# Filler matmuls at the experts' entry, a root moved to ScalarE and a reordered copy loop in a two-layer vision kernel

## The chip, the cores and the metric

The kernel runs on one core of a Trainium2 chip (trn2). The metric is the device time of one launch in microseconds. The core has TensorE (PE; its weight loads are shown apart, as PEld), VectorE (DVE), ScalarE (ACT), GpSimd (POOL) and SyncE (SP), whose queue here only issues transfers; ScalarE and GpSimd issue transfers too.

## The reference, cut to what matters

A small vision tower over 16 images: patches are embedded, a class token is put ahead of the 64 patch tokens, and two layers follow. What the change touches is the last part, a mixture of 64 experts over 16·65 = 1040 tokens with two experts for each token, and the dense layer behind it:

```python
combine = jnp.zeros((T, E), x.dtype).at[jnp.arange(T)[:, None], idx].set(w)
eh = jax.nn.silu(jnp.einsum('td,edf->tef', h, W1) + b1)
eo = jnp.einsum('tef,efd->ted', eh, W2) + b2
moe = jnp.einsum('te,ted->td', combine, eo)
shared = (jax.nn.silu(h @ Ws1 + bs1) @ Ws2 + bs2) * SHARED_SCALE
hmoe = (moe + shared).reshape(B, S, D)
f = _ln(hmoe, ffln_g, ffln_b)
f = jax.nn.silu(f @ Wf1 + bf1) @ Wf2 + bf2
return x + hmoe + f
```

`_ln` is a layer norm with gain and bias, D = 128, the hidden width is 512, all in float32.

## The kernel before, in words

Each engine has its own program, written out by hand; semaphores (`s["..."]`) order them. An engine runs its program in the order of the code.

**Experts.** The 2080 pairs of token and expert are sorted by expert and cut into blocks of at most 128 pairs of one expert. A block costs TensorE a `first(j)` (four matmuls, 128x128 times 128x128 columns, float32; the trace has two records for each) and a `second(j)` (four more). Between them VectorE adds the bias (`biased`, line 1643) and ScalarE applies silu (`squash`, line 1153); behind `second` ScalarE copies the result out of PSUM (`leave`, line 1149) and GpSimd scatters its rows to DRAM (line 1882). TensorE runs `first(b)` and then `second(b-2)`, so a squash has about a block's time to be done. SyncE loads 512 KB of weights for each block into eight buffers (`w_in`).

The first 16 blocks (`PEEL * U`) are unrolled, the others are in a hardware loop of eight blocks a trip (`Fori`); 48 blocks run with these inputs. During the unrolled blocks the sorted token rows still arrive: GpSimd gathers them in 17 pieces of 128 rows (line 1877, semaphores `g_in`), and TensorE transposes piece c in `turn(c)` (line 798), two pieces ahead of the block. `first` also reads its starting column into a register with a load from SBUF (`pe.value_load(offs...)`) before its matmuls. After block 8 a second table (`tabp`) is made, from which GpSimd gets the addresses of the scatters.

In the loop, ScalarE's step for block j is `squash(j)`, then the copy of the scatter addresses of block j-2 (`ixs`, line 1172), then `leave(j-2)`. The copy into `ixs` and `ysb` waits until the scatter that used that place before, eight blocks earlier, has landed (`yr_out`).

**Tail.** When all scatters have landed, SyncE and ScalarE read the rows back in four groups of 1, 2, 3 and 3 pieces of 128 tokens (`TAIL`). For each group VectorE adds the two experts' rows (`combine`, line 1715) and makes mean and variance and the inverse root by four polynomial steps (`moments`, lines 1727 to 1743); ScalarE normalises (`normalise`, line 1198), TensorE transposes (`turn_back`, line 883), ScalarE applies gain and bias (line 1207), TensorE makes the hidden layer (`last_hidden`, line 894), ScalarE its silu (line 1213), TensorE the output (`last_outputs`, line 906), VectorE adds the residual (`finish`, line 1751), and SyncE writes. Ahead of `turn_back(0)` TensorE runs `keep_warm(7, 16)`: 16 float32 matmuls of constants that nobody reads (line 457).

Of the kernel before, what the change touches and what calls it, by code (L numbers as in the profile page):

```python
# [22 lines left out]
NC = NI // CI  # L23
# [156 lines left out]
def build(nc, a, out):  # L180
# [6 lines left out]
    with ctx:  # L187
# [51 lines left out]
        def col(k):  # L239
            return small[:, k:k + 1]  # L240
# [210 lines left out]
        def _(pe):  # L451
# [340 lines left out]
            keep_warm(3, 2)  # L792
# [27 lines left out]
            turn(0)  # L820
            turn(1)
            for b in range(PEEL * U):
                pe.wait_ge(s[f"w_in{b % U}"], 16 * (b // U + 1))
# [102 lines left out]
        def _(act):  # L926
# [238 lines left out]
            with act.Fori(PEEL, act_trips) as it:  # L1165
                for j in range(U):
                    act.wait_ge(s["hps"], it * U + (j + 1))
                    squash(j)
                    k = (j - 2) % U
                    act.wait_ge(s["y_ps"], it * U + (j - 1 + U))  # L1170
                    act.wait_ge(s[f"yr_out{k % RING}"], it * (16 * U // RING) + 16 * ((j - 2 - U) // RING + 1))
                    nc.scalar.activation(ixs[:, k:k + 1], tabp[:, bass.ds(it * U + (j - 2), 1)], ACT.Copy)
                    leave(k, ysb)
# [9 lines left out]

            act.wait_ge(s["cmbs"], 1)
# [3 lines left out]
            for c, (lo, hi) in enumerate(TAIL):  # L1188
                for g, end, r in even(lo, hi):
                    src = yrow_dram[N + 128 * g:N + 128 * (end - 1) + r].rearrange("(g p) d -> p g d", p=r)  # L1190
                    act.dma_start(yl[0:r, NG + g:NG + end, :], src).then_inc(s[f"yl_in{c}"], 16)

# [9 lines left out]
            for c, (lo, hi) in enumerate(TAIL):  # L1202
                cols_c = slice(128 * lo, min(N, 128 * hi))
                if c < len(TAIL) - 1:
                    normalise(c)
                act.wait_ge(s["xf_ps"], c + 1)
                nc.scalar.activation(ff[:, cols_c], PS[:, c % 2, 0:cols_c.stop - cols_c.start], ACT.Identity,  # L1207
                                     scale=col(GF), bias=col(BF)).then_inc(s["ffs"], 1)
# [7 lines left out]
        def _(dve):  # L1216
# [491 lines left out]
            def combine(c):  # L1708
# [3 lines left out]
                for k in range(2):  # L1712
# [4 lines left out]
                    if k == 0:  # L1717
                        link(last)
                last.then_inc(s["hms"], 1)

            def moments(c):

                lo, hi = TAIL[c]
                r = 128
# [6 lines left out]
                link(last)  # L1731
# [23 lines left out]
            for c in range(len(TAIL)):  # L1755
                combine(c)
                moments(c)
                if c >= 2:
                    finish(c - 2)
# [161 lines left out]
```

## Time and profile before

| | |
|---|---|
| median of 3 runs | 284.35 us (284.28 to 285.11) |
| the profiled execution's own time | 287.19 us |
| its span in the trace | 285.3 us |
| TensorE busy | 254.7 us (89% of the span) |
| VectorE busy | 169.3 us (59%) |
| ScalarE busy | 130.2 us (46%) |
| GpSimd busy | 131.7 us (46%) |
| mean granted clock of TensorE | 0.946 of full |

The profiled execution took 287.19 us, 1.9 us of which lie around the span of 285.3 us. Times in the trace count from the span's start. "Granted clock" is the share of full speed that TensorE was given in a stretch: 1.00 is 2.4 GHz, 0.50 is 1.2 GHz. A value between means that the level changed within the stretch. A trace line such as `150.71 1.15 PE L804 MATMUL ... x8 [0.57 <-issue]` gives start, length, engine, line of the kernel, operation, tiles, shapes and count, and in brackets how long the engine was idle before and what ended that; "issue" is time in which it waited for nothing that the profile shows.

### The profile page before, as it was taken

Reading aid. Unit: us, or ns where it says so; the run is one execution under the profiler, and the core shown is the slowest. Engines: PE = TensorE matmul, PEld = TensorE weight load, DVE = VectorE, ACT = ScalarE, POOL = GpSimd, SP = SyncE. Lnnn points to the kernel's source line nnn. Section 1 sums busy time; section 2 is a strip of 40 time slices with the busy share of each in tenths; the row PEclk is TensorE's granted clock in tenths of the full one; section 3 lists DMA queues with packets and bytes.
Section 4 is the critical chain, followed back from the end, with each engine's and each line's share of the span. In section 5 each row is a group of like instructions: output and inputs, shape, how many; then the busy total and the mean of one; then the engine's idle time right before and its main releaser. Section 6 shows DMA issues by size and latency. Waiting matters only on the chain.

```text
span 285.3 us, 5531 instructions
## 1 busy us (share of the span) xinstructions
PE 254.7 (89%) x1665; PEld 215.4 (75%) x1667; DVE 169.3 (59%) x464; ACT 130.2 (46%) x330; POOL 131.7 (46%) x150
## 2 busy tenths in 40 slices
PE   8968877769899979978886999999999999996895
PEld 8946555557788854565565998999999999984774
DVE  2577798258496466897973596843333333148810
ACT  5241976853245451453311374444444444504552
POOL 0006940877997000158046662766666555511200
PEclk9997999998799999997796699999999999999799
DMA  7860000000000000011768777788989994031001
GB/s 258 294 250 1 0 1 0 0 2 1 0 0 2 0 2 1 0 34 49 233 223 284 246 230 267 240 286 295 317 299 328 311 315 158 20 112 50 9 20 47
DMA packets 17502, 36.99 MB, mean 130 GB/s; under 512 B 2879, under 2 KB 9414, under 8 KB 17226
## 3 DMA queue, kind: packets, MB, share of 16 engines
q1 hardware_dynamic: 13706, 32.99, 34.6%
q0 software_dynamic: 2080, 2.15, 2.5%
q10 hardware_dynamic: 1696, 1.61, 1.7%
q8 instruction: 10, 0.16, 0.2%
q14 instruction: 10, 0.08, 0.1%
HBM read 34.06 MB, written 4.74 MB: 136 GB/s over the span
## 4 chain that ended last, share of the span: by engine, by line
PE 67%; DVE 15%; ACT 8%; DMA 4%; issue 3%; POOL 2%; DVEq 0%; POOLq 0%; ACTq 0%
PE PS L811 15%; PE PS L804 15%; PE PS L457 5%; PE PS L906 3%; PE PS L602 3%; PE PS L614 2%; PE PS L894 2%; DMA R<-moe_rows,tabd 2%; PE PS L671 1%; PE PS L485 1%; PE PS L683 1%; PE PS L678 1%; PE PS L468 1%; PE PS L685 1%; PE PS L631 1%
## 5 line engine op out<-in xcount | busy, mean ns | idle before, releaser
L1643 DVE TENSOR_TENSOR R<-PS,b1blk 128x512 f32<-128x512 f32 x48 | 33.1, 690 | 41.7 <-PE PS L804 39.1
L804 PE MATMUL PS<-R 128*128 x384 | 54.0, 286 | 1.7 <-issue 1.7
L1153 ACT ACTIVATE R<-R 128x512 f32<-128x512 f32 x48 | 30.2, 630 | 53.0 <-DVE R L1643 53.0
L811 PE MATMUL PS<-R 128*128 128x128 f32 x384 | 51.4, 279 | 0.0
L804 PEld LDWEIGHTS PS<-R 128*128 128x128 f32 x384 | 49.3, 201 | 2.8 <-issue 2.7
L811 PEld LDWEIGHTS PS<-R 128*128 128x128 f32 x384 | 47.7, 196 | 0.0
L1882 POOL DMA_INDIRECT moe_out_rows<-R,ixs x32 | 31.4, 981 | 20.4 <-ACT R L1149 13.9
L1877 POOL DMA_INDIRECT R<-moe_rows,tabd x17 | 17.1, 1008 | 18.0 <-DVE tabd L1620 11.2
L457 PE MATMUL PS<-cst 128*128 128x256 f32 x82 | 22.9, 421 | 0.0
L1882 POOL DMA_INDIRECT moe_out_rows<-R,tabp x16 | 16.3, 1016 | 12.9 <-DVE tabp L1655 6.6
L1849 POOL TENSOR_TENSOR R<-R 128x1024 f32<-128x1024 f32 x8 | 20.5, 2604 | 0.1
L457 PEld LDWEIGHTS PS<-cst 128*128 128x128 f32 x82 | 16.9, 215 | 2.7 <-issue 0.4
L1796 POOL TENSOR_TENSOR R<-cst,R 128x1088 f32<-128x1088 f32 x2 | 4.0, 2012 | 23.1 <-DVE R L1281 23.1
L1149 ACT ACTIVATE R<-PS 128x128 f32<-128x128 f32 x48 | 12.4, 258 | 0.9 <-PE PS L811 0.9
L1326 DVE TENSOR_TENSOR RF<-PS,RF 128x260 f32<-128x260 f32 x12 | 5.1, 428 | 10.4 <-ACT RF L974 10.4
L1053 ACT ACTIVATE R<-PS,small 128x256 f32<-128x256 f32 x16 | 6.7, 470 | 9.9 <-PE PS L602 9.9
L894 PE MATMUL PS<-RF 128*128 128x128 f32 (+3 forms) x32 | 9.1, 435 | 2.0 <-ACT RF L1207 2.0
L906 PE MATMUL PS<-RF,R 128*128 128x128 f32 (+1 forms) x72 | 10.7, 295 | 0.1
L906 PEld LDWEIGHTS PS<-RF,R 128*128 128x128 f32 (+1 forms) x72 | 9.6, 193 | 1.5 <-ACT R L1213 0.6
L1902 POOL TENSOR_TENSOR R<-R 128x256 f32<-128x256 f32 (+3 forms) x5 | 3.3, 672 | 15.7 <-DVE R L1715 15.7
L1861 POOL TENSOR_SCALAR R<-R,lnv 65x128 f32<-65x128 f32 x4 | 2.9, 733 | 16.5 <-ACT R L1072 11.8
L1637 DVE TENSOR_SCALAR R<-PS,small 128x128 f32<-128x128 f32 (+1 forms) x17 | 6.7, 397 | 5.8 <-PE PS L798 5.6
(355 smaller groups left out, 511.6 us busy)
## 6 DMA issues: line engine op xcount, KB each, us to landing
R<-in_experts_w SPq DMA_DIRECT2D x48, 512.0 KB, 4.8
R<-in_L_ffn_W SPq DMA_DIRECT2D x2, 1024.0 KB, 6.1
R<-in_patches SPq DMA_DIRECT2D x2, 512.0 KB, 5.9
cst<-in_constants SPq DMA_DIRECT2D x1, 725.0 KB, 8.5
moe_rows<-R SPq DMA_DIRECT2D x1, 520.0 KB
residual_rows<-R SPq DMA_DIRECT2D x1, 520.0 KB
R<-in_tok_weights ACTq DMA_DIRECT2D x1, 512.0 KB, 4.2
RF<-in_L_ffn_Wf SPq DMA_DIRECT2D x2, 256.0 KB, 3.6
```

The lines of the kernel that those rows point to most:

```text
L457: mm(PS[:, bank, at:at + width], src[:, 0:128], src[:, 0:width], start=True, stop=True)
L602: last = mm(PS[:, e % 2, c * SL:(c + 1) * SL], w1a[:, e, c * 128:(c + 1) * 128], exT[:, e].rearrange("p b k -> p (b k)"), start=True, stop ...
L804: last = mm(PS[:, j % RING, c * CAP:(c + 1) * CAP], ring[j][:, c * 128:(c + 1) * 128], xTs[:, bass.ds(begin, CAP)], start=True, stop=True)
L811: last = mm(PS[:, 4 + j % RING, 128:256], hs[:, j % RING, c * CAP:(c + 1) * CAP], ring[j][:, F1 + c * D:F1 + (c + 1) * D], start=c == 0, s ...
L894: mm(PS[:, 2 + f, 0:cols_c.stop - cols_c.start], wf1[:, f * 128:(f + 1) * 128], ff[:, cols_c], start=True, stop=True)\
L906: last = mm(PS[0:rows(g), 6 + c % 2, at], fs[:, f, gc(g)], wf2[:, f, :], start=f == 0, stop=f == 3)
L1149: nc.scalar.activation(to[:, j, :], PS[:, 4 + j % RING, 128:256], ACT.Copy).then_inc(s["ysbs"], 1)
L1153: nc.scalar.activation(hs[:, j % RING, :], hpre[:, j % RING, :], ACT.Silu).then_inc(s["hss"], 1)
L1643: v.tensor_tensor(hpre[:, j % RING, :].rearrange("p (c q) -> p c q", c=4), PS[:, j % RING, :].rearrange("p (c q) -> p c q", c=4), bias, AL ...
L1849: p.tensor_tensor(prod[:, PB * q_:PB * q_ + PB, :], spread(uf[:, q_, :], 1, PB), vf[:, 0:PB, :], ALU.mult)\
L1877: pool.indirect_dma_start(out=xg[0:n, c, :], out_offset=None, in_=xrow_dram, in_offset=bass.IndirectOffsetOnAxis(ap=tabd[0:n, c:c + 1], ax ...
L1882: pool.indirect_dma_start(out=yrow_dram, out_offset=bass.IndirectOffsetOnAxis(ap=index, axis=0), in_=rows_from[:, j, :], in_offset=None, b ...
```

## The change

Four edits of code order, no edit of what is computed:

- **Fillers.** One more `keep_warm` matmul ahead of the experts, and a new `fill(bank, n)`: n matmuls of a 128x128 tile of ones with itself in bfloat16, into a PSUM bank whose content is overwritten later. Five stand behind `turn(0)`, four behind `turn(1)` and four at the head of each of blocks 1 to 4, which is behind the transposes `turn(2)` to `turn(5)`.
- **Loop.** ScalarE's step is now `ixs`, `leave(j-2)`, then `squash(j)`.
- **Tail, group 0.** The inverse root is made by ScalarE (Ln, Exp), with a table load before it (behind the copies of `cmbT`) and one after it; VectorE normalises group 0 (`first_rows`, in the middle of `combine(1)`) and applies gain and bias (`first_columns`).

```diff
-            keep_warm(3, 2)
+            keep_warm(3, 3)
+            def fill(bank, n):
+                for _ in range(n):
+                    mm(PS[:, bank, 0:128], ones_b[:, 0:128], ones_b[:, 0:128], start=True, stop=True)
...
             turn(0)
+            fill(0, 5)
             turn(1)
+            fill(0, 4)
             for b in range(PEEL * U):
+                if 1 <= b < 5:
+                    fill(b % RING, 4)
...
             with act.Fori(PEEL, act_trips) as it:
                 for j in range(U):
+                    k = (j - 2) % U
+                    act.wait_ge(s[f"yr_out{k % RING}"], it * (16 * U // RING) + 16 * ((j - 2 - U) // RING + 1))
+                    nc.scalar.activation(ixs[:, k:k + 1], tabp[:, bass.ds(it * U + (j - 2), 1)], ACT.Copy)
+                    act.wait_ge(s["y_ps"], it * U + (j - 1 + U))
+                    leave(k, ysb)
                     act.wait_ge(s["hps"], it * U + (j + 1))
                     squash(j)
-                    k = (j - 2) % U
-                    act.wait_ge(s["y_ps"], it * U + (j - 1 + U))
-                    act.wait_ge(s[f"yr_out{k % RING}"], it * (16 * U // RING) + 16 * ((j - 2 - U) // RING + 1))
-                    nc.scalar.activation(ixs[:, k:k + 1], tabp[:, bass.ds(it * U + (j - 2), 1)], ACT.Copy)
-                    leave(k, ysb)
...
+            nc.scalar.preload_act_table_set("natural_log_exp_and_others")
             act.wait_ge(s["cmbs"], 1)
...
+            act.wait_ge(s["nrm"], 1)
+            lo, hi = TAIL[0]
+            link(nc.scalar.activation(nw[:, 1, lo:hi], mv6[:, lo:hi, 1], ACT.Ln, bias=vec(V_EPS)))
+            nc.scalar.activation(nw[:, 1, lo:hi], nw[:, 1, lo:hi], ACT.Exp, scale=-0.5).then_inc(s["sdv"], 1)
+            nc.scalar.preload_act_table_set("silu_and_others")
...
+            def first_rows():
+                lo, hi = TAIL[0]
+                dve.wait_ge(s["sdv"], 3 * NC + 1)
+                for g in range(lo, hi):
+                    last = v.tensor_scalar(xf[:, g, :], base2[:, g, :], mv6[:, g, 0:1], nw[:, 1, g:g + 1],
+                                           ALU.subtract, ALU.mult)
+                last.then_inc(s["xfs"], 1)
+            def first_columns():
+                lo, hi = TAIL[0]
+                dve.wait_ge(s["xf_ps"], 1)
+                v.tensor_scalar(ff[:, 128 * lo:128 * hi], PS[:, 0, 0:128 * (hi - lo)], col(GF), col(BF), ALU.mult, ALU.add)\
+                    .then_inc(s["ffs"], 1)
...
-            for c in range(len(TAIL)):
+            combine(0)
+            spreads(0).then_inc(s["nrm"], 1)
+            combine(1, first_rows)
+            first_columns()
+            moments(1)
+            for c in range(2, len(TAIL)):
                 combine(c)
                 moments(c)
-                if c >= 2:
-                    finish(c - 2)
+                finish(c - 2)
```

TensorE's queue at the entry to the experts, before (L798 is `turn`, TENSOR_LOAD with the rows behind it the register load of `first`, L804 its matmuls):

```order
L457 MATMUL PS<-cst 128x256 x2
L816 TENSOR_LOAD trips
L816 ISA x2
L798 MATMUL PS<-cst,R 128x128 x2
L802 TENSOR_LOAD offs
L802 ISA x2
L804 ISA
L804 MATMUL PS<-R 128x128 x4
```

and with the change (L803 is `turn`, L797 the fillers, L807 the register load, L809 `first`):

```order
L457 MATMUL PS<-cst 128x256 x3
L821 TENSOR_LOAD trips
L821 ISA x2
L803 MATMUL PS<-cst,R 128x128
L797 MATMUL PS<-ones_b 128x128 x5
L803 MATMUL PS<-cst,R 128x128
L797 MATMUL PS<-ones_b 128x128 x4
L807 TENSOR_LOAD offs
L807 ISA x2
L809 ISA
L809 MATMUL PS<-R 128x128 x4
```

Each group of fillers stands between a transpose and the register load of the next `first`.

ScalarE's queue in the loop, before (L1153 is the silu, L1172 the address copy, L1149 the copy out of PSUM):

```order
L1153 ACTIVATE R<-R 128x512 [waits hps]
L1170 REGISTER_ALU
L1171 REGISTER_ALU [waits y_ps]
L1172 ISA [waits yr_out0]
L1172 ACTIVATE ixs<-tabp 128x1
L1149 ACTIVATE R<-PS 128x128
```

and with the change (L1178, L1158 and L1162 are the same three operations):

```order
L1178 ISA [waits yr_out0]
L1178 ACTIVATE ixs<-tabp 128x1
L1179 REGISTER_ALU
L1158 ACTIVATE R<-PS 128x128 [waits y_ps]
L1181 REGISTER_ALU
L1162 ACTIVATE R<-R 128x512 [waits hps]
```

The silu now stands behind the waits for the scatter's landing and for `second` of two blocks before.

## Rows read from the trace of the kernel before

**Rows 1.** The page, part 4: the chain that ended last, by engine

```profile
PE 67%; DVE 15%; ACT 8%; DMA 4%; issue 3%; POOL 2%; DVEq 0%; POOLq 0%; ACTq 0%
```

**Rows 2.** Timeline of TensorE, first blocks: start, length, engine, line, operation [idle before]

```profile
150.71 1.15 PE L804 MATMUL PS<-R 128*128 x8 [0.57 <-issue]
...
155.71 0.48 PE L798 MATMUL PS<-cst,R 128*128 128x128 f32 x1 [0.76 <-DMA R<-moe_rows,tabd]
...
156.56 2.07 PE L804 MATMUL PS<-R 128*128 x8 [0.38 <-issue]
...
160.35 1.91 PE L804 MATMUL PS<-R 128*128 x8
...
163.21 1.06 PE L804 MATMUL PS<-R 128*128 x8
```

**Rows 3.** Stretches: length, busy PE, PEld, DVE, ACT, POOL, granted clock, DMA share, GB/s

```profile
152.00:152.50 0.50, 0.41 (x1) 0.14 (x1) 0.50 (x1) 0.00 (x0) 0.20 (x2) 0.63 0.91 328
...
156.00:159.00 3.00, 2.62 (x12) 2.44 (x12) 1.54 (x4) 0.34 (x1) 1.91 (x2) 0.50 1.03 353
159.00:162.00 3.00, 3.00 (x16) 3.00 (x15) 1.59 (x4) 1.68 (x5) 2.00 (x2) 0.50 0.43 134
...
162.00:162.50 0.50, 0.50 (x5) 0.50 (x4) 0.20 (x1) 0.00 (x0) 0.32 (x1) 0.63 0.64 115
```

**Rows 4.** Timeline: sixteen-bit matmuls of 88 columns, eighteen back to back

```profile
172.77 1.18 PE L835 MATMUL PS<-R 128*128 128x88 f16 x18
```

**Rows 5.** Timeline where the loop begins: GpSimd, TensorE

```profile
190.76 0.98 POOL L1882 DMA_INDIRECT moe_out_rows<-R,tabp  x1 [1.35 <-DMA moe_out_rows<-R,tabp]
...
192.50 1.06 PE L811 MATMUL PS<-R 128*128 128x128 f32 x8
```

**Rows 6.** A group of the page (idle time last); timeline and chain of the loop's end

```profile
L804 PE MATMUL PS<-R 128*128 x384 | 54.0, 286 | 1.7 <-issue 1.7
...
244.31 2.86 PE L811 MATMUL PS<-R 128*128 128x128 f32 x24
...
245.33 0.63 ACT L1153 ACTIVATE R<-R 128x512 f32<-128x512 f32 x1 [0.90 <-DVE R L1643]
...
245.96 0.26 ACT L1149 ACTIVATE R<-PS 128x128 f32<-128x128 f32 x1
...
249.61 3.33 DMA moe_out_rows<-R,ixs
```

**Rows 7.** Timeline of the tail, groups 0 and 1

```profile
251.02 7.17 PE L457 MATMUL PS<-cst 128*128 128x256 f32 x32
...
255.22 0.74 DVE L1715 SCALAR_TENSOR_TENSOR R<-R,wts 128x128 f32<-128x128 f32 x2 [3.54 <-DMA R<-moe_out_rows]
...
258.83 0.33 PE L883 MATMUL PS<-cst,R 128*128 128x128 f32 x1 [0.63 <-ACT R L1198]
...
259.45 0.49 DVE L1727 BATCH_NORM_STATS2 st<-R 128x6 f32<-128x128 f32 x2
...
261.84 0.16 DVE L1743 SCALAR_TENSOR_TENSOR nw<-mv,nw 128x2 f32<-128x2 f32 x1
```

**Rows 8.** Group of ScalarE's instructions: count, busy us, mean ns, idle before

```profile
L1101 ACT ACT_TABLE_LOAD x1 | 1.3, 1283 | 0.0
```

**Rows 9.** The tail later: two stretches (columns as in rows 3), then the timeline

```profile
264.50:265.00 0.50, 0.50 (x4) 0.42 (x3) 0.43 (x4) 0.20 (x1) 0.28 (x1) 0.77 0.00 0
...
268.00:268.50 0.50, 0.50 (x6) 0.50 (x5) 0.47 (x3) 0.50 (x3) 0.00 (x0) 0.81 0.00 0
...
264.06 3.12 PE L894 MATMUL PS<-RF 128*128 128x256 f32 x8 [0.66 <-ACT RF L1207]
...
271.10 0.16 DVE L1743 SCALAR_TENSOR_TENSOR nw<-mv,nw 128x3 f32<-128x3 f32 x1
...
272.02 1.25 ACT L1198 ACTIVATE R<-R,nw 128x128 f32<-128x128 f32 x3
...
273.18 1.48 ACT L1213 ACTIVATE R<-PS,small 128x384 f32<-128x384 f32 x3
```

More of the change, by code:

```diff
@@ L1203, in _ @@
                 cols_c = slice(128 * lo, min(N, 128 * hi))
[L1204 to L1208, printed above, removed]
+                if c:
+                    if c < len(TAIL) - 1:
+                        normalise(c)
+                    act.wait_ge(s["xf_ps"], c + 1)
+                    nc.scalar.activation(ff[:, cols_c], PS[:, c % 2, 0:cols_c.stop - cols_c.start], ACT.Identity,
+                                         scale=col(GF), bias=col(BF)).then_inc(s["ffs"], 1)
                 for f in range(4):
@@ L1706, in _, with combine @@
             link(last)
-            def combine(c):
+            def combine(c, between=None):
                 lo, hi = TAIL[c]
@@ L1718, in combine, with spreads @@
                         link(last)
+                        if between:
+                            between()
                 last.then_inc(s["hms"], 1)
-            def moments(c):
+            def spreads(c):
                 lo, hi = TAIL[c]
-                r = 128
                 dve.wait_ge(s["hms"], c + 1)
@@ L1730, in moments @@
                     last = v.bn_aggr(mv6[0:rows(g), g, :], st6[0:rows(g), g, :])
-                link(last)
+                return last
+            def first_rows():
[10 more added lines that the diff above has]
+                    .then_inc(s["ffs"], 1)
+            def moments(c):
+                lo, hi = TAIL[c]
+                r = 128
+                link(spreads(c))
                 half, y, w, off = [nw[0:r, k, lo:hi] for k in range(4)]
```

## The prediction

> **What bounds the kernel now.** I read the chain of waits first: TensorE holds 67% of it and VectorE 15% [rows 1]. So an edit pays where it makes TensorE's queue shorter or faster, or in the tail, where VectorE is on the chain. Then I went along TensorE's timeline at the place of each edit.
>
> *Entry to the experts.* The eight matmul records of `first(0)` took 1.15 us, those of `first(2)` 2.07 [rows 2]. The stretches say why: the granted clock fell at about 152.1 (0.63 within 152.0 to 152.5), stayed at 0.50, and rose at about 162.3 [rows 3]. That is the lower level, 1.2 GHz, for 10.2 us. Before the fall TensorE had stood idle between its transposes and ahead of `first(0)` (0.57) [rows 2]; in the spell it had holes still (2.62 busy of 3 us from 156 to 159), and the clock came back only when it had been busy without a hole (3.00 of 3 us from 159 to 162). The reader is to see also that not all of the spell costs: `turn(3)` at 155.71 was released by a gather [rows 2], which comes no sooner from a faster TensorE. What counts is the slow work from 156.56 to 162.3.
>
> *Loop.* TensorE ran without a hole to 247.17: 24 records from 244.31 in 2.86 us, with the pipeline's end 0.11 us each, and `first` lost 1.7 us over all 48 blocks, most of it in the first three [rows 6]. In the slow spell `first(2)`, `second(0)` and the transpose behind them, 17 records, took 160.35 - 156.56 = 3.79 us, 0.22 each [rows 2]. ScalarE waits 0.90 us a block for VectorE, so it has room [rows 6].
>
> *Tail.* `turn_back(0)` started at 258.83, released by ScalarE [rows 7]. The 32 filler records of `keep_warm(7, 16)` had ended only at 251.02 + 7.17 = 258.19. So whatever makes group 0 ready sooner can pull TensorE ahead by 0.64 us at most.
>
> **The sum is made against the profiled execution** (span 285.3, own time 287.19). The runs' median 284.35 is 2.84 below its own time; I carry the differences over unchanged. What a measurement of this kernel can tell from no change is about 0.3%, 0.85 us: below 283.5 is faster, above 285.2 slower.
>
> **Part 1, fillers.** A filler is not in the trace. Below it lie the sixteen-bit matmuls of 88 columns, 1.18 / 18 = 0.066 us each with the pipeline's end in it [rows 4]; above it a float32 record of 128 columns, 0.11 at full and 0.22 at half clock. I take 0.06 and 0.11, nearest to the sixteen-bit row: 0.24 us for four at full clock, 0.43 at half. The extra `keep_warm` (two records, 0.43 to 0.45 us) and the first nine fillers lie in the waits for gathers 0 and 1 and for the register load; 0.57 us of idle time before `first(0)` covers the last four [rows 2]. Uncovered they would cost 0.45 + 0.5 us, but even so `turn(3)` waits for its gather and takes it all back: behind it the clock of the gathers counts, not TensorE's. Hence nothing.
>
> From 155.71 on, with the change:
> - `first(2)` waits for its register load, which now stands behind four fillers. Bounds 0 and 0.44; I take 0.2, four pairs of instructions at the 0.06 of rows 4: start 156.8 for 156.56.
> - The clock. Of the two holes around 155.7, the fillers close the one ahead of `first(2)` (0.38) [rows 2]; then `first(2)`, `second(0)` and so on follow without one. The tail's low spell, with TensorE dense in it, lasted from 264.7 to 268.2, a third of this one [rows 9]. I expect the level to rise one such step earlier, near 159.0 (a third of the spell, 3.4 us, ahead of 162.3).
> - 156.8 to 159.0 at half clock: 2.2 / 0.22 = 10 of the 16 records of `first(2)` and `second(0)`. The other six 0.66, transpose 0.11, four fillers 0.24: `first(3)` at 160.0. Sixteen records 1.78, transpose and fillers 0.35: `first(4)` at 162.1, before 163.21 [rows 2].
>
> So -1.1 us, held through the loop, because TensorE has no hole in it. The fillers at blocks 3 and 4 are paid in this sum (0.48); nothing hides them.
>
> **Part 2, loop order.** GpSimd waited for the landing of block 6's scatter until just ahead of 190.76 [rows 5]. `leave(14)` waits for the same landing, and the silu of block 16 now stands behind it: with 0.26 and 0.63 for the two [rows 6] it would end about 191.5, and `second(16)` wants it at 192.50 [rows 5]. Cover 1.0 us, price nothing. In steady state the silu starts some 0.3 us later and has a block's time: nothing.
>
> At the end it costs. `second(45)` ends near 245.4; `leave(45)` then goes first, and the silu of block 47 starts at about 245.6 and not at 245.33 [rows 6]. Its end, 245.96, was just when the weights for `second(47)` were taken (16 records after 244.31, 246.1). So TensorE's last block ends +0.25 later (bounds 0 and 0.3, the copy's length). The scatters come sooner: `leave(45)` at 245.45 for 245.96, and with GpSimd's three scatters back to back the last landing, 249.61 + 3.33 = 252.94 [rows 6], is 0.5 earlier. That moves VectorE's start of the tail to 254.7 from 255.22 [rows 7].
>
> **Part 3, tail.** Group 0 without the polynomial: two combine operations 0.74 and statistics 0.5 [rows 7] end about 256.0; Ln and Exp of one column, which the trace lacks, cost less than a silu of 512 columns, 0.63 each, so the root is there by 257.3; and `first_rows`, one VectorE operation of 128 columns, costs about what one of `combine` does, 0.37. So the rows are ready by 257.7 at the latest. But TensorE's filler now ends at 258.19 + 0.25 = 258.45. `turn_back(0)` starts at 258.5 for 258.83: -0.3, not the 1.6 that the removed chain suggests. VectorE, whose `first_columns` (again 0.37) stands ahead of `moments(1)`, waits for that transpose: 258.5 + 0.33 + 0.04 + 0.37 = 259.25 for its start of `moments(1)`, before 259.45 [rows 7]. So the inverse root of group 1, at 262.0 before (261.84 + 0.16), comes 0.2 sooner; I take 0.15 (bounds 0 and 0.4). The two table loads, 1.28 each [rows 8], fall in ScalarE's idle time: the first in 249.5 to 252.9, the second behind Exp, over by 258.6, with the silu wanted near 259.8.
>
> *The tail's clock.* It fell at about 264.7 [rows 9], behind a stretch where TensorE waited: the group's hidden layer began at 264.06, 0.66 us idle behind two transposes [rows 9]. If everything stands 1.1 + 0.15 earlier, that same point in time finds TensorE at dense work since 262.8; I expect no fall. The matmuls of group 1's hidden layer then take half their time, but VectorE's root for group 3, ready at 271.26 [rows 9], stays where it is but for the 0.15: ScalarE normalises group 3 for 1.25 us [rows 9] from 271.15 and goes on with the silus at 272.3, for 273.18 before [rows 9]. So 0.87 relative to the loop's end, of which 0.15 is counted: -0.72 more.
>
> **Sum of the likeliest case (A):** -1.1 - 0.15 - 0.72 = -1.97; 284.35 - 2.0 = 282.4 us.
>
> **A rule that speaks for another clock.** Before the fall at 152.1 TensorE ran transposes, and the clock fell in spite of them [rows 3]. The Trainium skill ("TensorE: Matmul & The Clock Gate", Part 4) says that transposes don't count as activity for the clock in the way that matmuls do. By that rule the fillers are the first activity that counts in those waits, and the level might hold throughout (case B). By the trace, which shows more idle time ahead of gather 3 than the fillers can fill, it falls.
>
> **The rivals.**
> - **A2:** the clock rises early, the tail's falls all the same. For it: the tail's fall hangs on where its holes lie against a moment that I know from one execution only. -1.1 - 0.15: 283.1 us.
> - **B, the clock holds at the entry:** `first(2)` and `second(0)` from 156.8 take 1.78, with 0.35 each time behind them; `first(4)` at 161.05, -2.2. With the tail's 0.87: 281.3 us. Against it: a fast `first(1)` only lengthens the 0.76 us of idle time ahead of `turn(3)` [rows 2], which has no filler in it.
> - **C, the fillers don't help:** the clock rises at 162.3 as before. `second(0)` ends 156.8 + 16 x 0.22 = 160.3, transpose and fillers at half clock 0.65, `first(3)` 160.95 to 162.6, `second(1)` to 163.5, 0.35 behind it, `first(4)` 163.85: +0.6. Less the tail's 0.15: 284.8 us. For it: from 152 to 156 the hole ahead of gather 3 stays, and nothing in the trace shows how much filling suffices.
> - **D, slower: ScalarE's silu gets stuck behind a scatter.** Place: the first trips of the loop, where a landing was only 1.0 us ahead of need (part 2). Each us of landing beyond that is a us of TensorE. It decides from a landing 1.0 + 2.0 = 3 us late; slower by 0.85 needs 3.9. Against it: the scatters start from `tabp`, which comes as much sooner as TensorE does. A stall of 4 us gives 285.4 us.
>
> **How the numbers follow.** A 0.38, A2 0.15, B 0.12, C 0.28, D 0.07. Faster: A, A2, B, less 0.03 for an A2 that lands short of 283.5: 0.62. Same: C and that rest, with D's smaller half: 0.31. Slower: 0.07, D's larger half and a C whose fillers cost their upper bounds. The range that leaves out 2 in 10 reaches from B's edge to C: 281.4 to 285.0.
>
> **What the profile after would show.** Part 1: a lower level that ends near 159; `first(4)` near 162.1; 16 filler records of about 0.06 to 0.11 us in blocks 1 to 4. Part 2: silu behind the copy, last scatter 0.5 us earlier, last `second` 0.25 later relative to the loop. Part 3: `turn_back(0)` right behind `keep_warm`, VectorE idle for a us ahead of `first_columns`; no lower level behind group 0. The prediction is wrong if the level at the entry ends where it did or never falls, if the tail still has its slow stretch, or if TensorE waits at block 16.

## The result and the profile after

| | changed kernel | kernel before |
|---|---|---|
| median, first comparison (20 runs each) | 284.52 us (282.41 to 292.21) | 286.71 us (284.28 to 289.97) |
| ratio, first comparison | 0.9932 [0.9906, 0.9958] | |
| median, second and later comparison (12 and 29 runs) | 284.78 us | 286.76 us |
| ratio, second comparison | 0.9936 [0.9893, 0.998] | |
| profiled execution: span | 284.4 us | 285.3 us |
| mean granted clock | 0.964 | 0.946 |

The change makes the kernel 0.7% faster by the ratio, 2.2 us between the medians of 20; forecast was 1.97 us. The time itself came out 2.1 us above the forecast of 282.4, since the 284.35 on which the sum was put was a low draw: no median of 20 to 35 runs of that kernel came out below 286.7. The medians are of all runs; the ratios leave out runs in the slower of two states that the kernel has whatever its edits. Both executions in the profiles are draws too, as the following rows show.

The chain by engine, of the page after. Against [rows 1] VectorE has 3 points more and DMA 2 fewer:

```profile
PE 68%; DVE 18%; ACT 7%; issue 3%; DMA 2%; POOL 1%; DVEq 0%; POOLq 0%; ACTq 0%
```

TensorE's timeline at the entry, which answers to [rows 2]. L803 is `turn`, L797 the filler, L809 `first`, L816 `second`:

```profile
150.71 0.44 PE L797 MATMUL PS<-ones_b 128*128 128x128 bf16 x5
152.00 0.39 PE L797 MATMUL PS<-ones_b 128*128 128x128 bf16 x4
152.72 1.15 PE L809 MATMUL PS<-R 128*128 x8 [0.33 <-issue]
155.31 0.33 PE L803 MATMUL PS<-cst,R 128*128 128x128 f32 x1 [1.43 <-DMA R<-moe_rows,tabd]
...
157.38 0.42 PE L803 MATMUL PS<-cst,R 128*128 128x128 f32 x1
157.60 0.63 PE L797 MATMUL PS<-ones_b 128*128 128x128 bf16 x4
158.02 2.02 PE L809 MATMUL PS<-R 128*128 x8
...
163.49 1.11 PE L809 MATMUL PS<-R 128*128 x8
```

The stretches around the low spell (columns as in [rows 3]):

```profile
156.50:157.00 0.50, 0.50 (x7) 0.50 (x6) 0.00 (x0) 0.00 (x0) 0.30 (x1) 0.95 1.04 344
157.00:160.00 3.00, 3.00 (x18) 2.94 (x17) 1.82 (x4) 0.63 (x1) 1.47 (x2) 0.50 0.97 347
160.30:160.80 0.50, 0.50 (x6) 0.50 (x6) 0.47 (x1) 0.00 (x0) 0.22 (x1) 0.94 1.07 339
```

Four fillers take 0.39 us at full clock and 0.63 at half. The lower level lies from 156.9 to 160.3, 3.4 us where it was 10.2. Yet `first(4)` starts at 163.49, not before the 163.21 of [rows 2]. The whole stage came later: `turn(0)` began at 150.58 against 148.75. Of these 1.83 us, 0.7 were there from 11 us on, and most of the rest arose in another low spell (139.9 to 146.7, where before had one half as long), in code that the change doesn't touch. From `turn(0)` on, `first(4)` took 12.91 us against 14.46.

Where the loop begins (answers to [rows 5]): GpSimd again waits for a landing. Block 16's silu (L1162) ends at 191.15 and its `second` (L816) starts at 192.84, so the silu is done 1.7 us ahead of need, where the sum had a cover of 1.0.

```profile
190.50 0.98 POOL L1926 DMA_INDIRECT moe_out_rows<-R,tabp  x1 [0.65 <-DMA moe_out_rows<-R,tabp]
190.53 0.62 ACT L1162 ACTIVATE R<-R 128x512 f32<-128x512 f32 x1
192.84 1.06 PE L816 MATMUL PS<-R 128*128 128x128 f32 x8
```

A group of the page, then the timeline of the loop's end (answer to [rows 6]). The copy (L1158) now stands ahead of the silu (L1162), the silu is what the last `second` waits for, and these 24 records take 3.10 us, not 2.86:

```profile
L809 PE MATMUL PS<-R 128*128 x384 | 52.5, 281 | 1.1 <-issue 1.1
...
244.65 3.10 PE L816 MATMUL PS<-R 128*128 128x128 f32 x24
245.75 0.28 ACT L1158 ACTIVATE R<-PS 128x128 f32<-128x128 f32 x1 [0.90 <-PE PS L816]
245.92 0.62 ACT L1162 ACTIVATE R<-R 128x512 f32<-128x512 f32 x1
246.59 0.97 PEld L816 LDWEIGHTS PS<-R 128*128 128x128 f32 x8 [0.18 <-ACT R L1162]
249.41 0.98 POOL L1926 DMA_INDIRECT moe_out_rows<-R,ixs  x1 [0.30 <-issue]
```

The tail (answer to [rows 7]). L1732 is `combine`, L1205 and L1206 are Ln and Exp on ScalarE, L1756 `first_rows`, L892 `turn_back`, L1764 `first_columns`, L1783 the last step of a root on VectorE:

```profile
251.60 7.17 PE L457 MATMUL PS<-cst 128*128 128x256 f32 x32
254.95 0.74 DVE L1732 SCALAR_TENSOR_TENSOR R<-R,wts 128x128 f32<-128x128 f32 x2 [2.69 <-DMA R<-moe_out_rows]
256.27 0.29 ACT L1205 ACTIVATE nw<-mv,cst 128x1 f32<-128x1 f32 x1 [5.17 <-DVE mv L1748]
256.60 0.20 ACT L1206 ACTIVATE nw<-nw 128x1 f32<-128x1 f32 x1
256.82 1.28 ACT L1207 ACT_TABLE_LOAD   x1
256.92 0.35 DVE L1756 TENSOR_SCALAR R<-R,mv,nw 128x128 f32<-128x128 f32 x1
258.61 0.27 PE L892 MATMUL PS<-cst,R 128*128 128x128 f32 x1
258.92 0.41 DVE L1764 TENSOR_SCALAR RF<-PS,small 128x128 f32<-128x128 f32 x1 [1.14 <-PE PS L892]
261.63 0.16 DVE L1783 SCALAR_TENSOR_TENSOR nw<-mv,nw 128x2 f32<-128x2 f32 x1
```

The reader is to see that group 0's rows are ready at 256.92 + 0.35 = 257.27 and that nothing takes them until TensorE's filler has run out 1.3 us later, and that VectorE, idle for 1.14 us, then begins group 1's statistics only behind that transpose.

The tail later (answer to [rows 9]): the level is full in both stretches, and ScalarE's last three silus start 272.24, where it was 273.18.

```profile
264.50:265.00 0.50, 0.50 (x4) 0.45 (x3) 0.40 (x4) 0.41 (x1) 0.07 (x1) 1.00 0.00 0
268.00:268.50 0.50, 0.23 (x3) 0.00 (x0) 0.47 (x3) 0.23 (x1) 0.21 (x1) 1.00 0.00 0
...
270.87 0.16 DVE L1783 SCALAR_TENSOR_TENSOR nw<-mv,nw 128x3 f32<-128x3 f32 x1
...
272.24 1.48 ACT L1230 ACTIVATE R<-PS,small 128x384 f32<-128x384 f32 x3
```

**Marks.** Absolute times of two executions can't be compared here, since each has its own low spells. So I measured each stage from a mark at its start: the entry from `turn(0)` to VectorE's bias addition (L1660) of block 4, the tail from that of block 47 (at 244.60 in the profile before, at 244.95 in that of the change). "Combine" is VectorE's first in the tail, "root" its last step for group 1, "finish" its last addition of all; "spell" is the low clock at the entry. "Low" is the mean low-clock time of a run, 2 x (1 - clock) x span; runs with over 30 us are left out of this mean.

| | entry | spell | combine | turn_back(0) | root | root to finish | low |
|---|---|---|---|---|---|---|---|
| before | 15.80 | 10.2 | 10.62 | 14.22 | 17.23 | 20.87 | 24.3 |
| changed | 14.06 | 3.4 | 10.00 | 13.66 | 16.68 | 20.14 | 21.0 |
| changed, again | 13.09 | none | 10.05 | 13.66 | 16.67 | 20.88 | 21.9 |
| fillers only | 15.05 | 3.4 | 10.36 | 13.95 | 16.97 | 20.14 | 21.2 |
| loop order only | 14.38 | 6.8 | 9.40 | 13.66 | 16.02 | 20.14 | 24.4 |
| tail only | 14.22 | 6.8 | 11.23 | 13.60 | 16.68 | 20.15 | 26.9 |
| loop order and tail | 15.80 | 10.2 | 9.55 | 13.66 | 16.68 | 20.14 | 26.0 |
| fillers and loop order | 14.35 | 3.4 | 9.81 | 13.66 | 16.43 | 20.15 | 20.4 |
| changed, `keep_warm(7, 13)` | 12.96 | none | 10.13 | 12.50 | 15.57 | 20.15 | 19.2 |
| changed, 18 more fillers | 13.30 | none | 8.83 | 13.66 | 16.68 | 20.88 | 19.1 |
| both of these | 13.05 | none | 8.86 | 12.37 | 15.38 | 20.14 | 18.2 |
| both, again | 13.53 | none | 8.92 | 12.37 | 15.38 | 20.14 | 19.9 |
| both, but no tail edit | 13.72 | none | 8.85 | 12.45 | 15.47 | 20.14 | 19.6 |
| both, `keep_warm(7, 10)` | 14.30 | none | 8.83 | 11.19 | 14.27 | 20.14 | 17.5 |

The table shows what no pair of profiles could. In the four kernels without fillers the spell at the entry lasted 6.8 or 10.2 us; in the five with the change's fillers 3.4 us or none; in the five with more of them there was none. The low-clock time of the runs falls in the same order: 24.3 to 26.9 us, 19.2 to 21.9, 17.5 to 19.9. The entry took 15.05, 13.90 and 13.58 us on the mean of the three groups, one execution for each kernel.

### The profile page after: what moved, and what is told of

The parts are those of the page before. It is cut to its first block, busy times and chain, and to the rows that moved or that the text cites. A ratio compares the mean times of both kernels' runs of the same rounds, so it can differ in the third digit from the quotient of the medians.

```text
span 284.4 us, 5558 instructions
## 1 busy us (share of the span) xinstructions
PE 253.5 (89%) x1693; PEld 214.7 (75%) x1694; DVE 168.8 (59%) x457; ACT 132.5 (47%) x332; POOL 132.4 (47%) x150
## 4 chain that ended last, share of the span: by engine, by line
PE 68%; DVE 18%; ACT 7%; issue 3%; DMA 2%; POOL 1%; DVEq 0%; POOLq 0%; ACTq 0%
PE PS L809 15%; PE PS L816 15%; PE PS L457 7%; PE PS L602 3%; PE PS L614 2%; PE PS L915 2%; DMA R<-moe_rows,tabd 2%; PE PS L671 2%; PE PS L485 1%; PE PS L683 1%; PE PS L776 1%; PE PS L678 1%; DVE R L1433 1%; PE PS L468 1%; PE PS L685 1%
## 5 line engine op out<-in xcount | busy, mean ns | idle before, releaser
L1660 DVE TENSOR_TENSOR R<-PS,b1blk 128x512 f32<-128x512 f32 x48 | 33.1, 690 | 40.2 <-PE PS L809 39.7
L809 PE MATMUL PS<-R 128*128 x384 | 52.5, 281 | 1.1 <-issue 1.1
L816 PE MATMUL PS<-R 128*128 128x128 f32 x384 | 50.9, 276 | 0.0
L809 PEld LDWEIGHTS PS<-R 128*128 128x128 f32 x384 | 47.7, 195 | 1.8 <-issue 1.6
L816 PEld LDWEIGHTS PS<-R 128*128 128x128 f32 x384 | 47.0, 193 | 0.2 <-ACT R L1162 0.2
L1162 ACT ACTIVATE R<-R 128x512 f32<-128x512 f32 x48 | 30.0, 624 | 22.7 <-DVE R L1660 22.7
L1158 ACT ACTIVATE R<-PS 128x128 f32<-128x128 f32 x48 | 13.1, 273 | 29.0 <-PE PS L816 29.0
L915 PEld LDWEIGHTS PS<-RF,R 128*128 128x128 f32 (+1 forms) x72 | 8.9, 180 | 2.1 <-ACT R L1230 1.3
L1448 DVE TENSOR_REDUCE kern<-R 128x8 f32<-128x1024 f32 (+1 forms) x8 | 9.8, 1225 | 0.0
```

What stands on the lines that cost most here:

```text
L809: last = mm(PS[:, j % RING, c * CAP:(c + 1) * CAP], ring[j][:, c * 128:(c + 1) * 128], xTs[:, bass.ds(begin, CAP)], start=True, stop=True)
L816: last = mm(PS[:, 4 + j % RING, 128:256], hs[:, j % RING, c * CAP:(c + 1) * CAP], ring[j][:, F1 + c * D:F1 + (c + 1) * D], start=c == 0, s ...
L915: last = mm(PS[0:rows(g), 6 + c % 2, at], fs[:, f, gc(g)], wf2[:, f, :], start=f == 0, stop=f == 3)
L1158: nc.scalar.activation(to[:, j, :], PS[:, 4 + j % RING, 128:256], ACT.Copy).then_inc(s["ysbs"], 1)
L1162: nc.scalar.activation(hs[:, j % RING, :], hpre[:, j % RING, :], ACT.Silu).then_inc(s["hss"], 1)
L1448: return v.tensor_reduce(kern[:, lo:hi], prod[:, lo:hi, :], AX, ALU.add)
```

## The experiments

The ratios of the first four are to 35 runs of before (286.91 us), of the next four to 27 (287.01), of the last four to 29 (286.76). The first eight ran on one chip, the last four on another.

**1. Fillers alone.** The change's first two hunks, the rest as before:

```diff
-            keep_warm(3, 2)
+            keep_warm(3, 3)
...
+            fill(0, 5)
             turn(1)
+            fill(0, 4)
             for b in range(PEEL * U):
+                if 1 <= b < 5:
+                    fill(b % RING, 4)
```

> The kernel before with the fillers alone (the third keep_warm matmul and the 25 fillers). Theory 1, the fillers shorten the slow spell at the experts' entry by one step of 3.4 us: first(4) stands 1.1 to 1.5 us nearer to turn(0) than before (before 14.5 us, from 148.75 to 163.21), and the time is 1.1 us (0.4%) below the kernel before; if the tail's slow stretch goes too, up to 1.9 us. Rival, the gain of the whole change comes from ScalarE's order and the tail, and the fillers only cost their 0.5 us at blocks 3 and 4: same or up to 0.6 us slower.

285.78 us, ratio 0.9961 [0.9925, 0.9997]: 1.1 us less, as the term -1.1 said, with an interval from 0.1 to 2.2 us. The low-clock time fell from 24.3 to 21.2 us. In its one profile `first(4)` stood 13.90 us behind `turn(0)`, 0.56 nearer than before and not 1.1 to 1.5. Its profiled execution had a 10.2 us spell ahead of the entry, so only distances within a stage are read from it.

**2. Loop order alone.** Only this hunk:

```diff
+                    k = (j - 2) % U
...
+                    leave(k, ysb)
                     act.wait_ge(s["hps"], it * U + (j + 1))
                     squash(j)
-                    k = (j - 2) % U
...
-                    leave(k, ysb)
```

> The kernel before with ScalarE's loop order alone. Theory 1: the last second() ends 0.25 us later relative to the loop's last first(), the last scatter lands 0.5 us sooner, and as the tail was gated by VectorE's chain from that landing, the root of group 1 comes 0.3 to 0.5 us sooner: 0 to -0.5 us in all, too little to tell from nothing. Rival, the silu gets stuck behind a scatter's landing in the first trips: TensorE waits at blocks 16 to 20 and the time is 1 us or more above before.

284.60 us, ratio 0.9941 [0.9908, 0.9974]. That is 2.3 us less where 0 to 0.5 was expected: by itself it gains about as much as the whole change, with no less low-clock time (24.4). The marks don't explain all of it. Its tail, VectorE: the root lies 1.2 us nearer to block 47's bias (243.51 in this execution) than before. Of that, 0.53 is the last scatter's earlier issue (4.47 behind the bias for 5.00), which the order brings; the other 0.69 is that the rows were there 4.93 us behind that issue and not 5.62, which differs between executions of one order (4.93 to 5.67 in the six with this order and without the additional fillers of 7).

```profile
252.91 0.74 DVE L1715 SCALAR_TENSOR_TENSOR R<-R,wts 128x128 f32<-128x128 f32 x2 [2.09 <-DMA R<-moe_out_rows]
...
259.53 0.16 DVE L1743 SCALAR_TENSOR_TENSOR nw<-mv,nw 128x2 f32<-128x2 f32 x1
```

Its entry, TensorE: without one filler, nearly the same distance from `turn(0)` (149.03) to `first(4)`, 13.03 us, as the changed kernel's 12.91; in 3, without a filler too, it was 12.88.

```profile
156.75 2.07 PE L804 MATMUL PS<-R 128*128 x8 [0.38 <-issue]
...
162.06 1.06 PE L804 MATMUL PS<-R 128*128 x8
```

So one pair of profiles couldn't show what the fillers do; the runs' low-clock time and the groups under the table do.

**3. Tail edit alone, 4. loop order and tail edit.** The hunks behind the loop, without the fillers, in 4 with the hunk of 2; of VectorE's part:

```diff
-            for c in range(len(TAIL)):
+            combine(0)
+            spreads(0).then_inc(s["nrm"], 1)
+            combine(1, first_rows)
+            first_columns()
+            moments(1)
+            for c in range(2, len(TAIL)):
```

> The kernel before with group 0's root on ScalarE and its normalisation on VectorE alone. Theory 1: turn_back(0) starts right behind keep_warm(7,16), 0.4 to 0.6 us sooner, the root of group 1 comes about 0.5 us sooner relative to the loop's end, -0.5 us in all. Rival, what the profile after showed there came from the clock (no slow stretch behind group 0): then the root of group 1 moves, but the time does not, 0 within 0.3%.

> The changed kernel without its fillers (keep_warm back to two matmuls), so loop order and tail together. Theory 1: -0.5 to -0.8 us against before, so the fillers are worth 1.1 us or more of the change's 1.9. Rival: it is as fast as the whole change (-1.9 us), and the fillers are worth nothing.

286.21 us, ratio 0.9983 [0.9946, 1.002], and 286.11 us, 0.9979 [0.9941, 1.0017]: neither is told from no change; the medians, 0.7 and 0.8 us below before, lie where they were expected (0.5, and 0.5 to 0.8). 4 is the change without its fillers: 284.52 with them, 286.11 without, and 5 us less low-clock time (26.0 to 21.0). Expectation 3 put the root 0.5 us sooner for an earlier `turn_back(0)`, and it came 0.55 sooner though the rows landed 0.6 later. In both the root stands at 16.68, though their combines lie 1.7 us apart (11.23 and 9.55). With the tail edit the root comes at the later of two: combine + 5.44 (in 3: 11.23 + 5.45), and `turn_back(0)` behind the filler + 3.02 (in 4: 13.66 + 3.02). Where the landing is early, the filler decides. Combine and root, of 3 (block 47's bias at 243.29) and then of 4 (246.70):

```profile
254.52 0.74 DVE L1728 SCALAR_TENSOR_TENSOR R<-R,wts 128x128 f32<-128x128 f32 x2 [4.15 <-DMA R<-moe_out_rows]
259.97 0.16 DVE L1779 SCALAR_TENSOR_TENSOR nw<-mv,nw 128x2 f32<-128x2 f32 x1
...
256.25 0.74 DVE L1728 SCALAR_TENSOR_TENSOR R<-R,wts 128x128 f32<-128x128 f32 x2 [2.23 <-DMA R<-moe_out_rows]
263.38 0.16 DVE L1779 SCALAR_TENSOR_TENSOR nw<-mv,nw 128x2 f32<-128x2 f32 x1
```

**5. Fillers and loop order, no tail edit.** The hunks of 1 and 2 together:

```diff
+            fill(0, 4)
...
+                    leave(k, ysb)
                     act.wait_ge(s["hps"], it * U + (j + 1))
```

> Fillers and loop order, without the tail edit. Theory 2: the tail edit is a loss once the loop order is there, because VectorE's first_columns waits for turn_back(0), which stands behind keep_warm(7,16). From the bias of block 47 to VectorE's last step of group 1's root it took 16.68 us in each of the three profiles with the tail edit, whatever the landing of the scatters, and 16.02 with the loop order alone. Expected here: 16.0 to 16.4 and a time 0.5 us below the changed kernel (ratio to before about 0.991). Rival: the 16.02 was one lucky landing; then 16.7 or more and no gain over the changed kernel.

285.35 us, ratio 0.9954 [0.9921, 0.9987], 0.8 us above the changed kernel where 0.5 below it was expected. The root came at 16.43, not at 16.02: this execution's landing was later, combine at 9.81. In all five kernels without the tail edit (before, 1, 2, 5, and 11 below) the root is combine + 6.61 or 6.62. So the theory that the tail edit is a loss isn't borne out: the changed kernel did no worse by its ratio (0.9932), and the 0.25 that the edit costs here by the marks isn't visible in the times.

**6. A shorter filler ahead of the tail.** The changed kernel with

```diff
-            keep_warm(7, 16)
+            keep_warm(7, 13)
```

> The changed kernel with keep_warm(7,13) in place of keep_warm(7,16), 1.3 us less of filler ahead of turn_back(0). Theory 2: turn_back(0) is gated by that filler, so it starts 1.2 to 1.3 us sooner (12.4 after block 47's bias, not 13.66), group 1's root 0.9 to 1.0 us sooner (15.7, not 16.68), and the time falls by as much: 1 us below the changed kernel. Rival: the filler's last 1.3 us is what keeps the clock up in the tail; then a slow spell appears behind group 0 in most runs, worth 0.7 us, and the two cancel.

283.58 us (6 runs), ratio 0.9888 [0.9834, 0.9942]. `turn_back(0)` at 12.50 for 13.66, the root at 15.57 = 10.13 + 5.44 for 16.68, and the tail's clock held. The median is 0.9 us below the changed kernel's, as expected.

**7. More fillers at the entry, 8. both.**

```diff
                 first(b % U, slice(b, b + 1))
+                if b < 2:
+                    fill((b + 1) % RING, 18)
```

> The changed kernel with 18 more fillers behind first(0) and 18 behind first(1), in the waits for gathers 2 and 3 (1.43 us idle ahead of turn(2) in the profile after). Theory 1: the fall of the clock at the entry comes from those two holes; with them filled the spell goes in most runs, the mean low-clock time falls by 3 us or more from the changed kernel's 21.0, first(4)'s bias stands 13.0 to 13.4 us behind turn(0) and not 14.06, and the time is 0.7 to 1.2 us below the changed kernel. Rival: the gathers, slowed by the weight loads, bound the entry by themselves; then the clock is up but the bias of block 4 stays at 14.0 and the time does not move.

> Both of the last two edits. Theory 1 and 2: they touch different places and add up, 1.7 to 2.2 us below the changed kernel, ratio to before about 0.987. Rival: as in its two parts, either of them is worth nothing.

285.3 us, ratio 0.9947 [0.9918, 0.9976], and 282.55 us, 0.9864 [0.9821, 0.9906]. TensorE in kernel 7: 18 fillers in 1.17 us, and ahead of the fourth transpose 0.34 us idle where it had been 0.76 [rows 2].

```profile
154.13 1.17 PE L797 MATMUL PS<-ones_b 128*128 128x128 bf16 x18
155.63 0.33 PE L803 MATMUL PS<-cst,R 128*128 128x128 f32 x1 [0.34 <-DMA R<-moe_rows,tabd]
...
160.89 1.11 PE L809 MATMUL PS<-R 128*128 x8
```

The clock stayed up from 152 to 158 (first line) and was low in the tail, shown in a stretch of group 1's hidden layer (second line):

```profile
152.00:158.00 6.00, 5.35 (x68) 4.97 (x65) 3.32 (x7) 1.26 (x2) 3.75 (x5) 1.00 1.03 385
264.00:264.60 0.60, 0.60 (x4) 0.51 (x3) 0.59 (x3) 0.22 (x2) 0.00 (x0) 0.50 0.00 0
```

What the additional fillers save in time is not shown. The low-clock time of 7 fell by 1.9 us, not by the 3 expected, and its time is 0.8 us above that of the change, not 0.7 to 1.2 below. No execution with them had a spell at the entry, but two without them (the changed kernel again, and 6) had none either. One thing that I had not expected goes with them: in all five kernels that have them VectorE's combine came 4.4 us behind the last scatter's issue, in the nine others 4.9 to 6.2. Why, or whether by chance, isn't shown.

**9. The changed kernel again, 10. both again, 11. both without the tail edit, 12. both with `keep_warm(7, 10)`**, on one chip. 9 and 10 have the edits of the change and of 8; 11 has 1, 2, 7 and the shorter filler of 6; 12 is 8 with

```diff
-            keep_warm(7, 13)
+            keep_warm(7, 10)
```

> The changed kernel once more, on the same chip as three variants of it. If the recorded base of 284.35 us was a low draw of a kernel that scatters by several us, the ratio to before comes out again near 0.993 (0.990 to 0.996) with before's median near 287. If the change does nothing and the first 0.9932 was luck, the ratio is 0.997 to 1.003. In its profile TensorE's turn_back(0) stands 13.66 us behind block 47's bias and the inverse root of group 1 16.68, whatever the low-clock spells did before.

> The best version so far once more (18 fillers behind blocks 0 and 1, keep_warm(7, 13)), on the same chip as the changed kernel. Theory: 1.3 us from the shorter filler and about 1 us from less low-clock time below the changed kernel: ratio to before 0.984 to 0.990, and 1.5 to 2.5 us below the changed kernel's median. Rival: the additional fillers are worth nothing on the mean (the run with them and a filler of 16 read 0.9947): then it is 0.9 to 1.3 us below the changed kernel.

> Fillers (with the additional 18 behind blocks 0 and 1), loop order and keep_warm(7, 13), but the tail's normalisation of group 0 as before the change. Theory: there the root of group 1 stands 6.6 us behind VectorE's first combine (before 17.23 - 10.62 = 6.61, loop order alone 16.02 - 9.40 = 6.62), and that combine follows the last scatter's landing. With the tail edit it was 5.44 (15.57 - 10.13) where the landing was late, and 6.52 where it was early and TensorE's filler still gated (15.38 - 8.86). So without the edit the root comes 15.4 to 16.8 behind block 47's bias, by the landing, and the time is 0.1 to 1.2 us above that of the kernel with all of it (ratio to before 0.987 to 0.991). Rival: the landing doesn't matter, the root stands at 15.4 to 15.6 and the tail edit is worth nothing: ratio as that of the full version to 0.1%.

> The changed kernel with 18 fillers behind blocks 0 and 1 and keep_warm(7, 10), six pairs of records fewer than the change. Theory: at 13 the filler still gated turn_back(0) when the scatter landed early (12.37 behind block 47's bias with a first combine at 8.86), so with 10 turn_back(0) comes at the later of 11.70 and first combine + 2.37, and the root of group 1 three us behind it or 5.44 behind the combine: 14.3 to 15.6, up to 1.0 us sooner than with 13. Rival 1: the rows are not ready sooner, turn_back(0) stays at 12.4 to 12.5 and the root at 15.4 to 15.6. Rival 2: the idle time of 0.7 us that opens on TensorE makes the clock fall at the start of the tail, in over half of the executions: mean low-clock time 3 us above that of keep_warm(7, 13) and a time 0.5 us or more above it.

*9:* 284.78 us, ratio 0.9936 [0.9893, 0.998], as expected. The change's worth came out the same a second time, against other runs of before. Its entry, though, is that of rival B:

```profile
156.44 1.15 PE L809 MATMUL PS<-R 128*128 x8 [0.32 <-issue]
...
160.83 1.11 PE L809 MATMUL PS<-R 128*128 x8
```

`first(2)` in 1.15 us, no low spell, `first(4)` 11.94 us behind `turn(0)` (148.89). A low spell from 261.8 then lay in the tail. The same kernel has both histories.

*10:* 284.41 us, ratio 0.9936 [0.9902, 0.9969]; the expectation (0.984 to 0.990) failed. The stages of the profiled execution repeat to 0.1 us in the tail, but the median of 12 lies 1.9 us above that of the same kernel in 8 (10 runs, on the other chip), with a mean low-clock time of 19.9 us for 18.2. That difference explains at most 0.6 us of the 1.9; the rest stays open.

*11:* 283.32 us, ratio 0.9905 [0.9868, 0.9942]. The landing was early, and the root stood at combine + 6.62 = 15.47 as the theory said:

```profile
251.60 0.74 DVE L1726 SCALAR_TENSOR_TENSOR R<-R,wts 128x128 f32<-128x128 f32 x2 [1.53 <-DMA R<-moe_out_rows]
...
258.22 0.16 DVE L1754 SCALAR_TENSOR_TENSOR nw<-mv,nw 128x2 f32<-128x2 f32 x1
```

That is 0.09 behind the 15.38 with the edit. So with a filler of 13 the edit has next to nothing to give when the landing is early. The times say no more for it: 11, without the edit, took 283.32 us, and 10, with it, 284.41.

*12:* 282.38 us (6 runs), ratio 0.9851 [0.9805, 0.9896], the lowest of all. Here the edit gives what it can:

```profile
252.24 4.58 PE L457 MATMUL PS<-cst 128*128 128x256 f32 x20
254.42 0.74 DVE L1734 SCALAR_TENSOR_TENSOR R<-R,wts 128x128 f32<-128x128 f32 x2 [1.51 <-DMA R<-moe_out_rows]
...
256.38 0.34 DVE L1758 TENSOR_SCALAR R<-R,mv,nw 128x128 f32<-128x128 f32 x1
256.77 0.14 PEld L894 LDWEIGHTS PS<-cst,R 128*128 128x128 f32 x1 [0.35 <-DVE R L1758]
...
259.86 0.16 DVE L1785 SCALAR_TENSOR_TENSOR nw<-mv,nw 128x2 f32<-128x2 f32 x1
```

TensorE's transpose is now released by VectorE's rows, not by the end of the filler, and the root comes at 14.27, combine + 5.44: 1.2 us sooner than combine + 6.62, where the root would stand without the edit for the same landing. That kernel, `keep_warm(7, 10)` without the tail edit, was not run, so the 1.2 is a mark of one profile and not a time. I had the filler's end at 11.70; by its length of 4.58 us it is 11.23. The clock didn't fall: low-clock time 17.5 us, the least of all. Against 10, on the same chip, it is 2.0 us less, of which the marks account for 1.1.

## Why the prediction was right or wrong

**What failed: the base.** "The runs' median 284.35 is 2.84 below its own time; I carry the differences over unchanged." The sum of the differences held: -1.97 forecast, -2.19 and -1.98 between the medians. The base did not. That 284.52 lies within 281.4 to 285.0 doesn't speak for case A: the range reached so far up for C, fillers that don't help. Before's medians are 286.71, 286.91, 287.01 and 286.76 in 20 to 35 runs each, and 284.35 lies at the lower end of what single runs gave (283.59 to 295.9). From the profiled execution's own time the sum would have been 287.19 - 1.97 = 285.2, from the later median 286.7 - 2.0 = 284.7. The row that spoke for it stood in the text: a median of three that agrees within 0.8 us and still is 2.84 below a fourth execution is no sign of a steady kernel. "What a measurement of this kernel can tell from no change is about 0.3%" was too small as well: the intervals of the ratios reach 0.26 to 0.54% to either side.

That the differences held is in part luck. Of -1.1 - 0.15 - 0.72 the first is borne out by the runs of fillers alone, the second was 0.55, and the third, the tail's clock, isn't a consequence of the change. By the prediction's own signs of being wrong, one of two profiles of the changed kernel fails twice: its level at the entry never fell, and its tail still had the slow stretch.

Why it scatters: in the changed kernel's 20 runs, time goes with low-clock time (correlation 0.94, 0.37 us for each us at the lower level; without the slowest run 0.82 and 0.33). Runs with 17 us took 282.4 to 283.7, one with 27.4 took 287.28, one with 41.2 took 292.21. Over all kernels, within each, the slope is 0.27 (runs over 30 us left out). Spells lie in stages that no edit touches too. The three runs of the base have no clock on record; that they drew little low-clock time is argued from the others.

**Fillers (-1.1).** The mechanism of the sum, a spell that ends one step earlier and `first(4)` at 162.1, is one of several histories. Relative to `turn(0)`, `first(4)` came 1.55 sooner in one execution of the changed kernel (A said 1.1) and 2.5 sooner in the other (B said 2.2); loop order alone, without a filler, came 1.43 sooner. So A, A2 and B weren't rivals of which one is true, but draws whose odds the fillers shift: a spell of 6.8 or 10.2 us in all four profiles without them, of 3.4 or none in all five with them. The mean worth stands in the runs of fillers alone, 1.1 us by the ratio, with 3 us less low-clock time; at 0.27 to 0.37 us each these make 0.8 to 1.1. The price of a filler was right: taken 0.24 us for four at full clock and 0.43 at half. Measured with the pipeline's end in it 0.39 and 0.63, without it, from a filler's start to the next `first`, 161.09 to 161.31 = 0.22 and 157.60 to 158.02 = 0.42:

```profile
161.09 0.39 PE L797 MATMUL PS<-ones_b 128*128 128x128 bf16 x4
161.31 1.11 PE L809 MATMUL PS<-R 128*128 x8
```

The rule on transposes that spoke for case B isn't settled by this: with the change's fillers in, the level held in two executions (9 and 6) and fell in three.

**C, the fillers don't help:** refuted for the clock by the length of the spells and the low-clock time of the runs; for the time by the 0.9961, though that interval ends just under 1.

**Loop order.** Price nothing in the loop: block 16's bias to block 47's took 55.39 us in before and in the profile of every kernel here, so rival D (the silu behind a late landing) happened in none of the 14. The last `second` +0.25: 3.10 - 2.86 = +0.24. The last scatter 0.5 earlier: 249.41 - 244.95 = 4.46 against 5.00, -0.54. What the sum missed is where the earlier landing goes. Without the tail edit the root follows it fully, 17.23 to 16.02; with it, under a filler of 16, the root stays at 16.68. The order's own share of that 1.2 is the 0.53 of the earlier scatter, still more than the -0.15 that the sum gave to parts 2 and 3 together; the rest is the landing's. Nor do the marks account for all of the 2.3 us that the runs of loop order alone gained; that stays open.

**Tail.** "`turn_back(0)` starts at 258.5 for 258.83: -0.3, not the 1.6 that the removed chain suggests" was the right mechanism. (The edit isn't one of code order alone, as the list of the change has it: group 0's root is made by Ln and Exp in place of the polynomial.) The rows came 1.3 us too soon for a filler that still ran, and VectorE's `first_columns` tied group 1's root to it. The size was off: -0.15 taken, bounds 0 to 0.4, measured 17.23 - 16.68 = 0.55. At the changed kernel's landing the root would stand at 10.00 + 6.62 = 16.62 without the edit, so the 0.55 came with the earlier landing and nothing of it from the tail edit. Relative to block 47's bias, `turn_back(0)` came 0.56 sooner and not 0.3, because its transpose starts before the modelled end of the filler's last record (258.61 against 251.60 + 7.17 = 258.77). The step from that transpose to the root was 3.01 us before and 3.02 after. That the edit takes back what an early landing gives is what the sum didn't see: 0.66 for the landing of experiment 2, 0.25 for that of 5, next to nothing for those of the two profiles of the change (10.00 and 10.05). The measured ratios of loop order alone and of the whole don't part these.

**The tail's clock (-0.72).** With a low spell in the tail the last finish lies 20.87 or 20.88 behind group 1's root, without it 20.14 or 20.15, in all fourteen executions. So the price, 0.73, was right to 0.01. That it would be saved wasn't a consequence of the change: the changed kernel has it in one execution and not in the other, and unchanged tails lack it too (kernel 1).

**The table loads** of 1.28 us each lay in ScalarE's idle time as forecast (249.82 and 256.82), with the first silu of the tail behind them.

**Not forecast:** blocks 4 to 16 took 24.93 us for 24.67, which gives back 0.26 of the entry's gain. Kernels without fillers read 24.67 to 24.76 and those with them 24.81 to 24.96, so 0.16 on the mean goes with the fillers. Why isn't shown.

## What to carry to other kernels

Before a difference is laid on a base, ask how far the profiled execution's own time lies from the runs' median: if by more than the effect, the base is a draw, and stages have to be compared by distances between marks, and the clock by its share over many runs. A filler that keeps an engine busy while it waits is a gate: when an edit makes the awaited data earlier, shorten the filler with it, or the edit gives nothing (here the root stayed at 16.68 with 16 pairs, however early the landing, and came at 14.27 with 10). Look also at what a moved operation newly ties together: `first_columns` tied VectorE's group 1 to TensorE's filler.

## What the hardware showed that I had not expected

- Low spells of the clock lasted 3.4, 6.8, 10.2 or 17.1 us in these traces and fell at other places in executions of one kernel. One us at the lower level went with about 0.3 to 0.4 us of time. A record takes 0.22 us there for 0.11, so a us of work without a hole would lose 0.5: by that estimate 55 to 75% of the low-clock time lay where TensorE was waited for.
- The chain behind VectorE's first combine was repeated to 0.01 us in all executions (6.61 or 6.62 to the root without the tail edit; from the root to the last finish 20.14 or 20.87, by the tail's clock), while the landing itself, from the last scatter's issue to the first combine, took from 4.4 us (8.83 - 4.46) to 6.2 (11.23 - 5.01).
- With six of the sixteen filler pairs ahead of the tail gone (7.17 us down to 4.58), the clock there did not fall in the profiled execution, and the mean low-clock time was the least of all kernels.
